# Softmax blocks transposed by VectorE and moved by DMA, in place of transposes on TensorE

### What does this kernel compute?

```python
# N=16, C=256, T=2048, H=8 heads of 32, CHUNK=64; all float32
def layer(x, ctx, mask, W_in, b_in, W_out, b_out):
    q, k, v = [(ctx.transpose(0, 2, 1) @ W.T + b).reshape(N, T // 64, 64, H, 32)
               for W, b in zip(split(W_in, 3), split(b_in, 3))]
    s = einsum('bnqhd,bnkhd->bnhqk', q, k) / sqrt(32)
    s = s + where(mask_of_keys > 0, 0.0, -1e9)
    o = einsum('bnhqk,bnkhd->bnqhd', softmax(s, axis=-1), v).reshape(N, T, C)
    out = (o @ W_out.T + b_out).transpose(0, 2, 1) * mask + x
    mu = mean(out, axis=2); var = mean((out - mu) ** 2, axis=2)
    return (out - mu) * rsqrt(var + 1e-5)
x = layer(x, ctx, mask, *L0)
x = layer(x, ctx, mask, *L1)
```

### What was edited?

TensorE's transposes, with ScalarE's evictions of them, and the four DMAs that moved a unit's values are gone. Each half of a unit's softmax is now transposed in place in 32x32 blocks by VectorE, and eight DMAs for each half (16 for a unit) exchange the blocks between partitions into one `softT` buffer. VectorE transposes the first half between the two parts of `take_out`, and the second half at the start of the next unit. In an odd unit the second `statistics` stands between that first transpose and the second part of `take_out`. Both parts of `store_o_lo` come ahead of the first sum. The key mask is made by two instructions. `attend` comes ahead of `score`. The layouts of the softmax, its scores and the attended values follow. The values go through the banks of `proj`, not of `scores`.

```diff
+            def move_softT(u, l, hf):
+                sp.wait_ge(transposed, 2 * u + hf + 1)
+                reached(sp, att_filled, u)
+                for c in range(2):
+                    for q in range(SIDES):
+                        for k in range(SIDES):
+                            src, dst = c * CHUNK + q * SQ, c * CHUNK + k * SQ
+                            sp.dma_start(softT[dst:dst + SQ, q, hf], soft[l][src:src + SQ, k, hf])\
+                              .then_inc(softT_moved[l], 16)
...
             def pe_unit(i, l):
                 u = 2 * i + l
-                if exists(u - 1, UNITS):
-                    for hf in range(HALVES):
-                        transposes(u - 1, 1 - l, hf)
+                attend(u - 2, l)
                 score(u)
-                if exists(u - 2, UNITS):
-                    attend(u - 2, l)
...
             def attend(u, l):
-                pe.wait_ge(v_moved, 64 * (u + 1))
+                pe.wait_ge(softT_moved[l], 128 * (u - l) + 256)
...
+            def transpose_soft(u, l, hf):
+                dve.wait_ge(divided, 2 * u + hf + 1)
+                nc.vector.transpose(half_of(soft[l], hf), half_of(soft[l], hf)).then_inc(transposed, 1)
...
-            def take_out(l, r):
+            def take_out(l, r, *tiles):
                 dve.wait_ge(mask_loaded[l], 16 * (r + 1))
-                for m in range(KT):
+                for m in tiles or range(KT):
                     dve.wait_ge(w_filled, 4 * r + 2 * l + m + 1)
...
                 for l in layers:
                     u = 2 * i + l
+                    if exists(u - 1, UNITS):
+                        transpose_soft(u - 1, 1 - l, 1)
                     for hf in range(HALVES):
                         mask_scores(u, l, hf)
                         maxima(u, l, hf)
...
                     if exists(u - 2, UNITS):
-                        store_o_lo(u - 2, l, 0)
+                        for g in range(KT):
+                            store_o_lo(u - 2, l, g)
                     sums(u, l, 0)
                     invert(u, l, 0)
-                    if exists(u - 2, UNITS):
-                        store_o_lo(u - 2, l, 1)
                     sums(u, l, 1)
                     invert(u, l, 1)
...
-                        take_out(l, r)
+                        take_out(l, r, 0)
+                    transpose_soft(u, l, 0)
                     if l == 1 and norm0:
                         dve.wait_ge(res1_added, r - LAG + 1)
                         statistics(1, r - LAG, b)
+                    if before:
+                        take_out(l, r, 1)
```

More of the change, by code:

```diff
@@ L42 @@
 SOFTMAXES = HALF_PAIRS * HEADS
+SQ = 32
+SIDES = CHUNK // SQ
 SCALE = float(HEAD_DIM) ** -0.5
@@ L87, in build_attention @@
         k_sb = sb("k", [P, KT, BLK])
[L90 to L95, removed]
+        v_sb = [sb(f"v{l}", [P, PAIRS, KT, P]) for l in range(LAYERS)]
+        soft = [sb(f"soft{l}", [P, SIDES, HALVES, ROW_TILES, HALF_PAIRS, KT, SQ]) for l in range(LAYERS)]
+        softT = sb("softT", [P, SIDES, HALVES, ROW_TILES, HALF_PAIRS, KT, SQ])
         top = sb("top", [P, LAYERS, HALVES, SOFTMAXES])
@@ L121, in build_attention @@
         scores = pb("scores", [P, ROW_TILES, BLK])
-        att = pb("att", [P, KT, BLK])
+        att = pb("att", [P, 2, BLK])
         proj = pb("proj", [P, 2, BLK])
-        probsT = [t[:, :, :].rearrange("p c (j r q) -> p c j r q", r=ROW_TILES, q=CHUNK) for t in (att, proj)]
+        scored = scores[:, :, :].rearrange("p r (s f x k) -> p r s f x k", s=SIDES, f=HALVES, k=SQ)
+        att_of = att[:, :, :].rearrange("p c (g x) -> p g c x", g=KT)
         stage = res[:, :, :, :].rearrange("p a k t -> p (a k t)")
@@ L143, in build_attention @@
         mask_loaded = [sem("mask0_loaded"), sem("mask1_loaded")]
-        v_moved, out_stored = sem("v_moved"), sem("out_stored")
-        ident_ready, consts_ready = sem("ident_ready"), sem("consts_ready")
+        softT_moved, out_stored = [sem(f"softT{l}_moved") for l in range(LAYERS)], sem("out_stored")
+        consts_ready = sem("consts_ready")
         first_w_hi_ready, first_w_lo_ready = sem("first_w_hi_ready"), sem("first_w_lo_ready")
@@ L162, in build_attention @@
         masked, topped, totalled, inverted = sem("masked"), sem("topped"), sem("totalled"), sem("inverted")
-        o_lo_stored, w_taken = sem("o_lo_stored"), sem("w_taken")
+        o_lo_stored, w_taken, transposed = sem("o_lo_stored"), sem("w_taken"), sem("transposed")
         key_neg_ready = sem("key_neg_ready")
@@ L186, in out_bank, with half_of, per_softmax, by_side @@
         def out_bank(u, m):
-            return scores[:, m if isinstance(u, int) and u == UNITS - 2 else 2 + m, :]
+            if isinstance(u, int) and u >= UNITS - 3 and u != UNITS - 2:
+                return proj[:, m, :]
+            return scores[:, 2 + m, :]
         def exists(index, count):
             return not isinstance(index, int) or 0 <= index < count
+        def half_of(t, hf):
+            return t[:, :, hf].rearrange("p s r c g k -> p s (r c g k)")
+        def per_softmax(t, hf):
+            return t[:, :, hf].rearrange("p s r c g k -> p (r c g) s k")
+        def by_side(t, hf):
+            return t[:, :, hf].rearrange("p s r c g k -> p s (r c g) k")
+        def per_key(t):
+            return t.unsqueeze(1).unsqueeze(3).to_broadcast([P, SIDES, SOFTMAXES, SQ])
+        def by_chunk(t):
+            return t.rearrange("p (c x) -> p c x", c=2)
+        def in_order(t):
+            return t.rearrange("p (c j q) -> p j c q", c=2, q=CHUNK)
         def reached(eng, semaphore, count):
@@ L217, in store_out @@
                 sp.dma_start(at(out_blocks, i), res[:, i % RES_RING]).then_inc(out_stored, 16)
-            def move_values(u, l):
-                sp.wait_ge(v_stored, 2 * u + 2)
-                reached(sp, att_filled, u - 1)
+            def move_softT(u, l, hf):
+                sp.wait_ge(transposed, 2 * u + hf + 1)
+                reached(sp, att_filled, u)
                 for c in range(2):
-                    for g in range(KT):
-                        sp.dma_start(v_sb[l][g * CHUNK:(g + 1) * CHUNK, :, c, :],
-                                     v_new[c * CHUNK:(c + 1) * CHUNK, :, g, :]).then_inc(v_moved, 16)
+                    for q in range(SIDES):
[3 more added lines that the diff above has]
+                              .then_inc(softT_moved[l], 16)
             def sp_block(r, norm1=False):
-                move_values(2 * r + 1, 1)
+                for hf in range(HALVES):
+                    move_softT(2 * r, 0, hf)
                 reached(sp, x_added, r)
@@ L233, in sp_block @@
                 if exists(r + 2, BLOCKS):
-                    sp.wait_ge(key_neg_ready, r + 2)
+                    sp.wait_ge(key_neg_ready, SIDES * (r + 2))
                     load_key_mask(r + 2)
-                if exists(r + 1, BLOCKS):
-                    move_values(2 * r + 2, 0)
-                if norm1:
+                if not exists(r + 1, BLOCKS):
+                    store_out(r - RES_RING, norm1_done, r - RES_RING + 1)
+                for hf in range(HALVES):
+                    move_softT(2 * r + 1, 1, hf)
+                if norm1 and exists(r + 1, BLOCKS):
                     store_out(r - RES_RING, norm1_done, r - RES_RING + 1)
@@ L271, in _ @@
             load_mask(0, 0)
-            sp.wait_ge(key_neg_ready, 1)
+            sp.wait_ge(key_neg_ready, SIDES)
             load_key_mask(1)
@@ L342, in project_values @@
                     tok = slice((2 * half + j) * P, (2 * half + j + 1) * P)
-                    passes(scores[:, half, j * CH:(j + 1) * CH],
+                    passes(proj[:, half, j * CH:(j + 1) * CH],
                            [(c[:, k, tok], w[:, k, 2 * CH:3 * CH]) for w, c in
@@ L359, in fill_v @@
             def fill_v(u, l, half):
-                reached(pe, masked, 2 * u)
+                pe.wait_ge((k_stored, q_stored)[half], 2 * u + 2)
                 project_values(l, half)
             def fill_out(u, l, m):
-                if exists(u + 1, UNITS):
-                    pe.wait_ge(masked, 2 * u + 6 if exists(u + 2, UNITS) else 2 * UNITS)
+                if not isinstance(u, int) or u < UNITS - 3:
+                    pe.wait_ge(masked, 2 * u + 6)
+                elif u == UNITS - 3:
+                    pe.wait_ge(v_stored, 2 * UNITS)
+                elif u == UNITS - 2:
+                    pe.wait_ge(masked, 2 * UNITS)
                 else:
-                    pe.wait_ge(w_taken, TAKEN + 2 * u - 1 + m)
+                    pe.wait_ge(w_taken, TAKEN + 2 * u - 3 + m)
                 pe.wait_ge(o_lo_stored, 2 * u + 2)
@@ L374, in fill_out @@
                 passes(out_bank(u, m),
-                       [(w[:, k, m * P:(m + 1) * P], o[:, k, :]) for w, o in
+                       [(w[:, k, m * P:(m + 1) * P], in_order(o[:, k, :])) for w, o in
                         ((w_out_lo[l], hi), (w_out_hi[l], lo), (w_out_hi[l], hi)) for k in range(KT)],
```

(109 more changed lines are left out.)

41 lines of the change are left out of this document (14 added, 27 removed).

### What does the profiler show before the change?

One profiled execution on the slowest core, in us unless ns is written; L12 is line 12 of the kernel. 1 busy time (PEld: TensorE's weight loads), 2 busy tenths in 40 slices (PEclk: granted clock), 3 DMA queues, 4 the chain that ended last, 5 costly groups with the idle time before them and its releaser, 6 DMA issues.

```text
span 2054.9 us, 103948 instructions
## 1 busy us (share of the span) xinstructions
PE 2009.0 (98%) x44556; PEld 1731.5 (84%) x44556; DVE 1567.0 (76%) x2006; ACT 1358.1 (66%) x1852; POOL 1448.8 (71%) x746
## 2 busy tenths in 40 slices
PE   8899999999999999999999999999999999999994
PEld 6788888888888888888888888888888888888883
DVE  4677777877877877777778778778778778777776
ACT  4456666666676676676676667666766766766765
POOL 4566677777677777777777776767777777776765
PEclk9999999999999999999999999999999999999997
DMA  4233333333342442342333333433333323423423
GB/s 116 66 97 87 85 97 99 102 117 91 111 117 84 112 123 84 107 123 89 107 111 101 107 108 94 117 98 104 117 93 109 117 86 112 121 84 107 124 75 129
DMA packets 246985, 212.22 MB, mean 103 GB/s; under 512 B 48816, under 2 KB 181168, under 8 KB 246960
## 3 DMA queue, kind: packets, MB, share of 16 engines
q1 hardware_dynamic: 246960, 211.88, 35.5%
HBM read 111.16 MB, written 33.55 MB: 70 GB/s over the span
## 4 chain that ended last, share of the span: by engine, by line
PE 96%; DVE 1%; issue 1%; POOL 1%; ACT 0%; DMA 0%; SPq 0%; ACTq 0%; POOLq 0%; DVEq 0%
PE proj L303 36%; PE scores L303 35%; PE scores L393 10%; PE att L434 9%; PE att L412 4%; PE proj L412 3%; POOL res L913 0%; DMA bias_out<-b_out_dram 0%; DVE soft L692 0%; DVE stats L730 0%; POOL soft L896 0%; DVE o_lo L679 0%; DVE top L700 0%; DVE res L849 0%; ACT res L565 0%
## 5 line engine op out<-in xcount | busy, mean ns | idle before, releaser
L890 POOL TENSOR_TENSOR soft<-soft,top 128x1024 f32<-128x1024 f32 x256 | 494.8, 1933 | 398.4 <-DVE top L700 398.3
L896 POOL TENSOR_TENSOR soft<-soft,inv_total 128x1024 f32<-128x1024 f32 x256 | 487.9, 1906 | 136.4 <-DVE inv_total L708 136.3
L692 DVE TENSOR_TENSOR soft<-scores,key_neg 128x1024 f32<-128x1024 f32 x256 | 312.2, 1220 | 156.7 <-PE scores L393 151.4
L704 DVE TENSOR_REDUCE total<-soft 128x16 f32<-128x1024 f32 x256 | 312.3, 1220 | 57.3 <-ACT soft L548 43.4
L303 PE MATMUL proj<-ctx_hi,w_in_lo 128*128 128x512 f32 x1022 | 337.9, 412 | 2.3 <-ACT softT L544 1.6
L544 ACT ACTIVATE softT<-att 128x1024 f32<-128x1024 f32 x128 | 131.1, 1025 | 299.8 <-PE att L412 299.7
L303 PE MATMUL proj<-ctx_hi,w_in_hi 128*128 128x512 f32 x1022 | 321.6, 396 | 0.0
L303 PE MATMUL proj<-ctx_lo,w_in_hi 128*128 128x512 f32 x1022 | 321.0, 395 | 0.0
L700 DVE TENSOR_REDUCE top<-soft 128x16 f32<-128x1024 f32 x256 | 312.4, 1220 | 8.8
L559 ACT ACTIVATE o_hi<-att,bias_in 128x512 fp32r<-128x512 f32 x254 | 160.7, 684 | 211.4 <-PE att L434 211.4
L548 ACT ACTIVATE soft<-soft 128x1024 f32<-128x1024 f32 x256 | 269.8, 1054 | 20.2 <-POOL soft L890 19.5
(11 more groups left out here) (75 smaller groups left out, 3437.5 us busy)
## 6 DMA issues: line engine op xcount, KB each, us to landing
v<-v_new SPq DMA_DIRECT2D x512, 128.0 KB, 2.4
mask<-mask_dram SPq DMA_DIRECT2D x128, 256.0 KB, 3.4
x_raw<-x_dram SPq DMA_DIRECT2D x64, 512.0 KB, 4.2
out_dram<-res SPq DMA_DIRECT2D x64, 512.0 KB, 2.7
ctx_raw<-ctx_dram SPq DMA_DIRECT2D x63, 512.0 KB
key_mask<-mask_dram SPq DMA_DIRECT2D x128, 64.0 KB, 3.0
res<-w_in_t_dram SPq DMA_DIRECT2D x3, 256.0 KB, 6.1
res<-w_in_t_dram SPq DMA_DIRECT2D x1, 768.0 KB, 7.0
```

The costliest lines, as they stand in the source:

```text
L692: nc.vector.tensor_tensor(soft[l][:, hf].rearrange("p r c g k -> p r (c g k)"), scores[:, :, hf * cols:(hf + 1) * cols], key_neg[:, hf].re ...
L704: nc.vector.reduce_sum(total[:, l, hf, :], per_softmax(soft[l][:, hf]), AX.X).then_inc(totalled, 1)
L890: nc.gpsimd.tensor_tensor(per_softmax(soft[l][:, hf]), per_softmax(soft[l][:, hf]), top[:, l, hf, :].unsqueeze(2).to_broadcast([P, SOFTMAX ...
L896: nc.gpsimd.tensor_tensor(per_softmax(soft[l][:, hf]), per_softmax(soft[l][:, hf]), inv_total[:, l, hf, :].unsqueeze(2).to_broadcast([P, S ...
```

### How fast was the old version?

| what | value |
|---|---|
| time, median of 3 runs | 2056.57 us (2055.04 to 2057.33) |
| time of the profiled execution | 2056.69 us |
| its span | 2054.9 us |
| TensorE busy (matmul) | 2009.0 us, 98% |
| VectorE busy | 1567.0 us, 76% |
| ScalarE busy | 1358.1 us, 66% |
| GpSimd busy | 1448.8 us, 71% |
| granted TensorE clock, mean | 0.989 |
| DMA, share of 16 engines | 35.5% |
| DMA issues for the values, `v<-v_new` | 512, of 128 KB each |

### What was predicted before the run?

TensorE was taken to bound the kernel before; after the change, odd units wait for GpSimd's residual. The sum was 2057 + 115 (59 blocks) - 3 (first blocks) + 6 (end) = 2175 us; forecast 2170 us, range 2090 to 2270.

### Faster or slower?

Slower: a run takes 13.9% more time than it did.

The changed kernel takes 2340.67 us (median of 4 runs, 2339.31 to 2341.74) against 2055.81 us for the kernel before on the same chip: a ratio of 1.139, 95% interval 1.137 to 1.141. It is 285 us slower.

The account below looks back on a forecast made before the run.

Parts of the forecast that it names:

- The main cause of the loss: Odd units: take_out's second part waits behind statistics needing GpSimd's residual, delaying the next score; 115 us over 59 blocks.
- the statistics at 15.0 us after the mask: Odd units: low-part stores before the first sum delay division and residual by 0.75 us, from 14.3 to about 15.0.
- the 18.7 of the forecast: Odd unit's length: statistics and take_out end at about 17.1 us, score takes 1.6, then the next mask starts.
- score takes 1.6: TensorE's score after take_out in an odd unit was put at 1.6 us.
- an even unit takes 14.4: Even units have room for VectorE's added transposes, so they were given TensorE's shorter unit of 14.4 us.
- the pair at 33.1: An odd and an even unit together take 33.1 us against 31.15 before, 1.95 us more.
- The end: The kernel's end loses about 6 us, an estimate, since transposed halves go through DMA there.
- the start: The first blocks gain some 3 us.
- The price of a transpose: Each VectorE transpose of 1024 elements costs about what the mask costs over the same elements, 1.23 us.
- a transpose hides behind the scores: VectorE's second transpose in an odd unit runs beside TensorE's score; no time was added for it.
- The DMAs: 16 DMA issues a unit on one queue were named as a risk of a slower kernel, with no size given.
- The way to a faster kernel, 1910 us: If the residual comes early enough for take_out not to hold score, TensorE's saving stays: 2057 - 147; faster had chance 0.14.

### Why was the prediction right in its direction and wrong in its size?

The forecast was a slower kernel, 2170 us in a range of 2090 to 2270; the measured time is 2340.67 us, 285 us above before instead of 114.

**The main cause of the loss was seen, and it is confirmed.** In odd units the second part of the output's eviction stands behind statistics that wait for GpSimd's residual, and the next scores wait for that eviction. With the eviction moved ahead of the statistics, and nothing else, the kernel took 2162.18 us: this order costs 178 us of the 285. TensorE's wait before the scores was 4.0 us in an odd unit with it and 0.35 us without it.

**The step that failed: the statistics at 15.0 us after the mask.** The sum let the division and the residual slip by 0.75 us, for the low-part stores, and counted nothing for the key mask, which the change splits in two instructions. They took 2.23 us together where one had taken 0.42, since the second was held until GpSimd's subtraction ended. They lie on the chain to the residual: the statistics began 16.1 us after the mask. With the key mask moved to where GpSimd is idle, and nothing else, they began after 14.3 us and the kernel took 2240.64 us, 100 us less. This is the largest missing term, and with it gone the odd unit takes 18.5 us, near the 18.7 of the forecast. Before, the one instruction began 0.16 us ahead of GpSimd's and was through almost at once; a second one right behind it began when the subtraction was already running. The Trainium skill, "SBUF — State Buffer", section "Who interferes with whom", says that VectorE in a 2-port mode, which a tensor_scalar can enter, and GpSimd contend for shared ports, and that the one that comes second is blocked for the whole of the other; the 2.04 us against 0.28 us here agree with it. That this instruction runs in such a mode no run here shows directly.

**The steps "score takes 1.6" and "an even unit takes 14.4" were mis-sized, by the slow clock.** After 4 us without work TensorE's granted clock was 0.50, the 1.2 GHz level, and the scores took 2.26 us. The slow clock also ran into the even unit, whose first projections took 1.05 to 1.22 us for two matmuls in place of 0.62 to 0.73. The even unit lasted 15.7 us where the granted clock was 0.50 at its start, 14.7 where it was 0.78 there, and 14.2 in the first blocks, which have no such pause. The odd unit was put at 18.7 us and lasted 20.6; the pair at 33.1 and lasted 35.3 or 36.3, on average 35.8. With the key mask moved the pair still took 34.1 us, and what it has over the forecast, 1.0 us, lies in its even unit of 15.6 us: some 60 us over the kernel, an estimate from these averages. The end was mis-sized too: 15 us longer than before, where 6 were put; the start was 5 us shorter, where 3 were put.

**The price of a transpose was right.** It was put at 1.23 us from the mask's instruction and took 1.234 us. That a transpose hides behind the scores was right as well: with VectorE's transposes left out the kernel still took 2331.56 us, only 9 us less.

**The DMAs were right to be left out of the sum.** In the changed kernel TensorE waits 1.2 us for them before the attended values of an odd unit, and then 4.0 us before the scores, for the eviction. An earlier end of the attended values would only have lengthened the second wait; that is argued from the trace, and no run took the DMAs away from the changed kernel alone. With 16 DMAs a unit in place, the two moves above won back 276 of the 285 us.

**The way to a faster kernel, 1910 us, was further off than put.** It was said that the saving would stay if the eviction did not hold the scores. With the eviction ahead and the key mask moved the kernel took 2064.4 us, 9 us above before, and none of TensorE's 147 us was left in its time. TensorE's work went to an engine that then was busy 181.5 us of 200, and to a queue whose 16 issues take 10.1 us of each unit. On another chip, where the kernel before took 2059.03 us, the kernel with both moves and without VectorE's transposes took 2036.03 us, and with both moves and 4 DMAs for 16 it took 2058.75 us. Either limit by itself keeps most of the saving away. What remains with both gone was not measured, nor what the queue would allow if the loads that stand ahead of its transfers stood behind them.

### What carries over to other kernels?

On an in-order engine, look at what stands behind an instruction that already waits: the 0.64 us of waiting that cost nothing became a 4 us stop of the busiest engine once an urgent eviction was placed behind it. Count every small instruction that a change splits or shifts, and look what the neighbouring engine does at that moment. A pause of the clocked engine costs more than its length: price the work behind it from a row at the lower clock. When work leaves the bounding engine, add up the period of each engine and each queue that receives it, not only the one that was relieved.

### What did the runs show of the hardware?

- The same VectorE instruction (tensor_scalar, 128x256 float32) took 0.28 us beside an idle GpSimd and up to 2.04 us when it came just behind the start of a GpSimd tensor_tensor of 1.92 us. VectorE's maxima over 1024 elements, which read one tensor, took their usual 1.22 us beside the same kind of GpSimd instruction (begun at 1023.25, beside one from 1022.17 to 1024.09).
- After a 4.0 us pause TensorE's granted clock was 0.50 over the next 2.3 us. After one of 2.24 us (in the kernel with the key mask alone moved) it was 0.87 over the scores and 0.50 over the 2.7 us behind them. After waits of 1.50 and 0.35 us with the attended values between them (in the kernel with the eviction alone moved) it was 1.00 over the scores.
- A VectorE transpose in 32x32 blocks of 128x1024 float32 took 1.234 us, about as long as the addition of the mask over as many elements, 1.220 us.
- An issue on the queue cost about the same for 64 KB as for 256 KB, a median of 0.590 us and 0.587 us, while the median time to landing was 2.0 us and 4.6 us.
